# A graph network on one core: the stretch between attention and layers, with VectorE adding the input rows two tiles at a time, ScalarE zeroing the layers' sums and the rows stored in seven pieces

**Profiler page.** How to read it: one execution, slowest core, us unless ns; L and a number is a source line. 1 busy time by engine, 2 the same in 40 slices (tenths; PEclk the granted TensorE clock), 3 DMA queues, 4 the chain that set the end, 5 groups by cost and what they waited for, 6 DMA issues and landing times.

```text
span 6477.2 us, 156321 instructions
## 1 busy us (share of the span) xinstructions
PE 5172.6 (80%) x24117; PEld 4021.1 (62%) x24117; DVE 5348.0 (83%) x11689; ACT 1027.8 (16%) x3839; POOL 4646.2 (72%) x4925
## 2 busy tenths in 40 slices
PE   4677777578888888888887888886888887777777
PEld 3677776456666666666665666665666665655665
DVE  6777777868888888888887888886988888888888
ACT  3777777410000010000010000000000001000001
POOL 3777777357777767777777777776777776777776
PEclk7988999699999999999999999998999999999999
DMA  5444444143333343333343333345333334333334
GB/s 152 117 117 117 117 114 113 54 144 109 109 109 108 108 133 111 110 110 109 109 142 108 110 110 109 109 127 152 110 110 109 109 109 139 110 110 110 109 109 139
DMA packets 354303, 746.69 MB, mean 115 GB/s; under 512 B 101963, under 2 KB 198018, under 8 KB 353570
## 3 DMA queue, kind: packets, MB, share of 16 engines
q0 software_dynamic: 233136, 640.34, 35.0%
q1 hardware_dynamic: 68420, 58.67, 2.9%
q10 hardware_dynamic: 52014, 40.69, 2.0%
HBM read 686.35 MB, written 52.95 MB: 114 GB/s over the span
## 4 chain that ended last, share of the span: by engine, by line
PE 18%; issue 16%; POOL 10%; DVE 9%; DMA 5%; DVEq 4%; SPq 1%; ACT 0%; POOLq 0%; ACTq 0%
PE psum L1157 17%; POOL RING L445 10%; DMA RING<-y_table,gidx 5%; DVE onehot L773 3%; DVE BOTH L908 3%; DVE RING L908 3%; DVEq L908 1%; DVEq L244 1%; DVEq L773 1%; PE psum L1168 1%; SPq L283 1%; DMA BOTH<-in_src 0%; DVEq L901 0%; DVE tileT L926 0%; DVE BOTH L941 0%
## 5 line engine op out<-in xcount | busy, mean ns | idle before, releaser
L445 POOL DMA_INDIRECT RING<-y_table,gidx x4025 | 3806.6, 946 | 1382.5 <-issue 1051.5
L1157 PE MATMUL psum<-RING,onehot 128*128 128x256 f32 x16120 | 3918.6, 391 | 875.7 <-DVE onehot L773 318.3
L1157 PEld LDWEIGHTS psum<-RING,onehot 128*128 128x128 f32 x16120 | 2902.6, 190 | 1862.5 <-DVE onehot L773 1213.8
L773 DVE TENSOR_SCALAR onehot<-psum,loc 128x256 f32<-128x256 f32 x4160 | 1977.2, 475 | 276.0 <-PE psum L1157 221.4
L908 DVE TENSOR_TENSOR BOTH<-BOTH,psum 128x512 f32 x2496 | 1687.7, 676 | 284.5 <-PE psum L1157 282.5
L908 DVE TENSOR_TENSOR RING<-RING,psum 128x512 f32 x1664 | 1124.8, 676 | 182.6 <-PE psum L1157 179.0
L426 POOL DMA_INDIRECT RING<-att_table,gidx x832 | 790.9, 951 | 347.1 <-issue 230.6
L1065 PE MATMUL psum<-onehot,RING 128*87 128x128 f32 x4992 | 699.1, 300 | 189.2 <-DVE onehot L776 80.1
L496 ACT ACTIVATE RING<-RING 128x64 f32<-128x64 f32 x3264 | 781.5, 337 | 0.2
L1065 PEld LDWEIGHTS psum<-onehot,RING 128*87 128x87 f32 x4992 | 632.5, 173 | 238.4 <-DVE onehot L776 99.2
L810 DVE TENSOR_TENSOR BOTH<-BOTH,psum 87x384 f32 x832 | 457.4, 550 | 156.3 <-PE psum L1065 151.1
(11 more groups left out here) (175 smaller groups left out, 1344.6 us busy)
## 6 DMA issues: line engine op xcount, KB each, us to landing
horner<-y_table ACTq DMA_DIRECT2D x8320, 1.0 KB
wA<-y_table SPq DMA_DIRECT2D x8320, 1.0 KB
RING<-y_table,gidx POOLq DMA_INDIRECT x4025
y_table<-ybuf ACTq DMA_DIRECT2D x196, 128.0 KB
RING<-att_table,gidx POOLq DMA_INDIRECT x832
y_table<-ybuf SPq DMA_DIRECT2D x49, 128.0 KB
res_table<-RING SPq DMA_DIRECT2D x1, 6272.0 KB, 23.7
BOTH<-res_table SPq DMA_DIRECT2D x1, 6272.0 KB, 29.5
```

Of the source, the lines that this page charges most:

```text
L445: pool.indirect_dma_start(rows[:, t % BODY, :], None, table, bass.IndirectOffsetOnAxis(ap=gidx[:, t:t + 1], axis=0)).then_inc(rows_landed[ ...
L773: nc.vector.tensor_scalar(onehot[:, slot, :], columns, loc[:, col], None, ALU.is_equal).then_inc(onehot_ready, 1)
L1157: last = nc.tensor.matmul(agg[:, s, w * D:(w + 1) * D], onehot[:, s, w * P:(w + 1) * P], fetch[who][:, b, :] if who else rows[:, h * GROUP ...
```

**Old kernel.**

| what | before |
|---|---|
| median of 3 runs | 6477.27 us |
| the profiled execution: its time / its span | 6479.06 us / 6477.2 us |
| VectorE, TensorE, GpSimd, ScalarE busy | 83%, 80%, 72%, 16% |
| store of the result rows, from issue to landing | 23.7 us |
| 1191 to 1264 us (49 tiles copied out and added): VectorE, GpSimd, ScalarE, TensorE busy | 69.33, 34.98, 23.17, 32.56 us |
| 1264 to 1279 us (to the second normalisation): VectorE, GpSimd busy | 14.31, 11.11 us |
| 1279 to 1334 us (table of the first layer): TensorE, VectorE, ScalarE busy | 52.73, 36.63, 27.30 us |
| 1334 to 1354 us: mean busy share of the DMA engines | 0.80 |

**Task.**

```python
h = jnp.maximum(_layernorm(x, axis=-1), 0.0)            # x: 6250 nodes x 256
x = x + _L0_gnn_ref(h, W, a, edges)                     # attention over 106250 edges, 4 heads, relu at its end
h = jnp.maximum(_layernorm(x, axis=-1), 0.0)
x = x + _L1_gnn_ref(h, edges, W0, W1)                   # 5 layers
...
# inside _L1_gnn_ref, per layer k
agg = jax.ops.segment_sum(x[row] * norm, col, num_segments=n)
x = x @ W0[k].T + agg @ W1[k].T
```

**Change tried.** VectorE does the division and the addition, on two tiles at a time (128x512), and takes the statistics of the previous pair between them; the cut at zero moves into ScalarE's copy out of PSUM, now a Relu. GpSimd has no part in the stretch any more. ScalarE zeroes `SUMS[0]`, one tile after each tile that it normalises. SyncE stores the result rows in seven pieces as the tiles are added, ahead of the table's stores.

```diff
@@ sync
+            for g in range(NB):
+                sp.wait_ge(sums_taken, ((g + 1) * U + 1) // 2)
+                tiles = slice(g * U, (g + 1) * U)
+                sp.dma_start(res_table[g * U * P:(g + 1) * U * P, :].rearrange("(n p) f -> p n f", p=P), res3[:, tiles, :]).then_inc(res_sent, 16)
             send_y(0)
-            sp.dma_start(res_table.rearrange("(n p) f -> p n f", p=P), res3).then_inc(res_sent, 16)
@@ gpsimd
-            pool.wait_ge(x_again[0], 16)
-            for n in range(NT):
-                if n == HALF * PX // D:
-                    pool.wait_ge(x_again[1], 32)
-                pool.wait_ge(sums_taken, n + 1)
-                pool.tensor_tensor(res3[:, n, :], res3[:, n, :], taken(n)[:, 0:D], ALU.add).then_inc(res_ready, 1)
-            pool.memset(SUMS[0], 0.0).then_inc(acc_clear, 1)
@@ scalar
             for n in range(NT):
                 act.wait_ge(sums_tr, n + 1)
-                if n >= 5:
-                    act.wait_ge(res_ready, n - 4)
-                act.activation(taken(n)[:, 0:HD + 1], tps[:, n % 2, 0:HD + 1], ACT.Copy).then_inc(sums_out, 1)
+                if n >= 4 and n % 2 == 0:
+                    act.wait_ge(sums_taken, n // 2 - 1)
+                act.activation(taken(n)[:, 0:HD + 1], tps[:, n % 2, 0:HD + 1], ACT.Relu).then_inc(sums_out, 1)
@@ scalar, second_normalise
                     act.activation(tileS[:, u % 2, :], res3[:, bass.ds(n, 1), :], ACT.Relu, bias=shift[:, bass.ds(n, 1)],
                                    scale=rstd[:, bass.ds(n, 1)]).then_inc(x0_ready, 1)
+                    act.activation(SUMS[0][:, bass.ds(n, 1), :], iota_free[:], ACT.Copy, scale=0.0).then_inc(acc_clear, 1)
@@ vector
-            for n in range(NT):
-                dve.wait_ge(sums_out, n + 1)
-                rden = rden2[:, n % 2, :]
-                link(nc.vector.tensor_scalar(rden, taken(n)[:, D:HD], 1e-30, None, ALU.max))
-                link(nc.vector.reciprocal(rden, rden))
-                heads = taken(n)[:, 0:D].rearrange("p (h o) -> p h o", h=HEADS)
-                nc.vector.scalar_tensor_tensor(heads, heads, 0.0, rden.unsqueeze(2).broadcast_to([P, HEADS, DH]), ALU.max, ALU.mult).then_inc(sums_taken, 1)
-                if n >= 3:
-                    dve.wait_ge(res_ready, n - 2)
-                    nc.vector.bn_stats(stats[:, n - 3, :], res3[:, n - 3, :])
+            def add_attention(p):
+                tiles = slice(2 * p, min(2 * p + 2, NT))
+                count = tiles.stop - tiles.start
+                first = 2 + 2 * (p % 2)
+                got = ybuf[:, first:first + count, :]
+                rden = rden2[:, 0:count, :]
+                dve.wait_ge(sums_out, tiles.stop)
+                nc.vector.tensor_scalar(rden, got[:, :, D:HD], 1e-30, None, ALU.max).then_inc(dve_step, 1)
+                if p > 0:
+                    dve.wait_ge(sums_taken, p)
+                    row_statistics(2 * p - 2)
+                dve.wait_ge(dve_step, links[0] + 1)
+                nc.vector.reciprocal(rden, rden).then_inc(dve_step, 1)
+                if p > 0:
+                    row_statistics(2 * p - 1)
+                dve.wait_ge(dve_step, links[0] + 2)
+                heads = got[:, :, 0:D].rearrange("p u (h o) -> p u h o", h=HEADS)
+                links[0] += 2
+                link(nc.vector.tensor_tensor(heads, heads, rden.unsqueeze(3).broadcast_to([P, count, HEADS, DH]), ALU.mult))
...
+                nc.vector.tensor_tensor(res3[:, tiles, :], res3[:, tiles, :], got[:, :, 0:D], ALU.add).then_inc(sums_taken, 1)
+
+            for p in range((NT + 1) // 2):
+                add_attention(p)
...
-            dve.wait_ge(res_ready, NT)
-            for n in range(NT - 3, NT):
-                nc.vector.bn_stats(stats[:, n, :], res3[:, n, :])
```

More of the change, by code:

```diff
@@ L214, in program @@
     weighted, weighted_last, rescaled = S("weighted"), S("weighted_last"), S("rescaled")
-    sums_tr, sums_out, sums_taken, res_ready, degrees_ready, deg_in = S("sums_tr"), S("sums_out"), S("sums_taken"), S("res_ready"), S("degrees_ready"), S("deg_in")
+    sums_tr, sums_out, sums_taken, degrees_ready, deg_in = S("sums_tr"), S("sums_out"), S("sums_taken"), S("degrees_ready"), S("deg_in")
     acc_free, acc_clear = S("acc_free"), S("acc_clear")
@@ L253, in taken @@
     def taken(n):
-        return ybuf[:, 2 + n % 5, :]
+        return ybuf[:, 2 + n % 4, :]
     def all_tiles(engine, body, peel):
@@ L393, in _ @@
                         sp.wait_ge(y_sent[u], 16 * NB * k)
-                    sp.wait_ge(res_sent, 16)
+                    sp.wait_ge(res_sent, 16 * NB)
                     sp.dma_start(SUMS[(LAYERS - 1) % 2][:, 0:NT, :], res_table.rearrange("(n p) f -> p n f", p=P)).then_inc(res_in, 16)
@@ L529, in second_normalise @@
                                    scale=rstd[:, bass.ds(n, 1)]).then_inc(x0_ready, 1)
+                    act.activation(SUMS[0][:, bass.ds(n, 1), :], iota_free[:], ACT.Copy, scale=0.0).then_inc(acc_clear, 1)
             all_tiles(act, second_normalise, False)
+            act.activation(SUMS[0][:, NT, :], iota_free[:], ACT.Copy, scale=0.0).then_inc(acc_clear, 1)
             act.wait_ge(last_ready, 1)
@@ L842, in _, with row_statistics @@
                 make_onehot(t, slice(t, t + 1), iota_free[:])
-            for n in range(NT):
-                dve.wait_ge(sums_out, n + 1)
-                rden = rden2[:, n % 2, :]
-                link(nc.vector.tensor_scalar(rden, taken(n)[:, D:HD], 1e-30, None, ALU.max))
-                link(nc.vector.reciprocal(rden, rden))
-                heads = taken(n)[:, 0:D].rearrange("p (h o) -> p h o", h=HEADS)
-                nc.vector.scalar_tensor_tensor(heads, heads, 0.0, rden.unsqueeze(2).broadcast_to([P, HEADS, DH]), ALU.max, ALU.mult).then_inc(sums_taken, 1)
-                if n >= 3:
-                    dve.wait_ge(res_ready, n - 2)
-                    nc.vector.bn_stats(stats[:, n - 3, :], res3[:, n - 3, :])
+            def row_statistics(n):
+                nc.vector.bn_stats(stats[:, n, :], res3[:, n, :])
@@ new lines, in add_attention @@
+            def add_attention(p):
[17 more added lines that the diff above has]
+                link(nc.vector.tensor_tensor(heads, heads, rden.unsqueeze(3).broadcast_to([P, count, HEADS, DH]), ALU.mult))
+                if p == 0:
+                    dve.wait_ge(x_again[0], 16)
+                if 2 * p <= HALF * PX // D < tiles.stop:
+                    dve.wait_ge(x_again[1], 32)
+                nc.vector.tensor_tensor(res3[:, tiles, :], res3[:, tiles, :], got[:, :, 0:D], ALU.add).then_inc(sums_taken, 1)
@@ L853, in _ @@
+            for p in range((NT + 1) // 2):
+                add_attention(p)
+            dve.wait_ge(sums_taken, (NT + 1) // 2)
+            row_statistics(NT - 1)
             dve.wait_ge(deg_in, NT)
             nc.vector.tensor_scalar(dinv[:], degree[:], 1.0, None, ALU.max).then_inc(degrees_ready, 1)
-            dve.wait_ge(res_ready, NT)
-            for n in range(NT - 3, NT):
-                nc.vector.bn_stats(stats[:, n, :], res3[:, n, :])
             layernorm(stats)
@@ L920, in layer @@
                 if k == 1:
-                    dve.wait_ge(acc_clear, 2)
+                    dve.wait_ge(acc_clear, 1 + NT + 1)
                 def stage_x0(i):
@@ L949, in layer @@
                 if k == 1:
-                    dve.wait_ge(res_sent, 16)
+                    dve.wait_ge(res_sent, 16 * NB)
                 if k == LAYERS - 1:
```

**Effect.** About level: a run takes 0.49% less time than it did.

In the first comparison the changed kernel took 6445.36 us (median of 5 runs, 6439.87 to 6458.18) against 6477.62 us before: ratio 0.9951, 95% interval 0.9940 to 0.9961. Run once more beside the experiments, unaltered, it took 6441.94 us (6441.08 to 6442.21) against 6479.31 us: ratio 0.9942, interval 0.9926 to 0.9959. So it is faster by 32 to 37 us.

The account below looks back on a forecast made before the run. The prediction held that nothing runs beside the stretch from attention's last step to the first layer, so savings there move the end: 13 + 10.5 + 7 - 1 = 29.5 us, giving 6448 us, between 6439 and 6462.

Parts of the forecast that it names:

- The tiles: Division and addition of the 49 tiles before the layers: 73.5 us would become 60 us for 25 pairs, saving about 13 us.
- the chain across two engines: In the 49 tiles: division, addition and VectorE's small operations form one chain over GpSimd and VectorE, 73.5 us in all.
- The zeroing: After the tiles: VectorE stands still until GpSimd has zeroed the sums; without that, statistics follow about 10.5 us sooner.
- The store: First layer: SyncE's index load behind the 6272 KB store makes its step late; GpSimd's 7.28 us stall goes, saving 7 us.
- the first rows landing earlier: Start of the first layer: claimed to save nothing beyond the stall, since GpSimd issues gathers in the meantime.
- ScalarE's zeroing: Table's loop: about 0.4 us per tile barely fits 0.48 us idle, charged 1 us; setting the pace would eat 37 us.

**Why the prediction was right, and where its terms were off.**

The main cause: VectorE takes the 49 tiles two at a time (1.09 us for a tile instead of 1.50), and no zeroing on GpSimd holds it up behind them. From the first copy of attention's sums to the first normalisation it took 58.2 us instead of 87.2 us, in a stretch where nothing else runs. That the whole would be faster by about 30 us was right (6448 us forecast, 6445.4 us measured, 6441.9 us when run once more), but of its three terms two were too small, and a loss of about 6 us, which no term had, covered for about half of what they missed. So it is partly luck that the number came within 3 us in the first comparison.

- *The tiles, forecast at 13 us: too small, and for a partly wrong reason.* With the additions put back on GpSimd tile by tile, this stage was 19.3 us longer. The forecast took 2.4 us for a pair; it took 2.18 us, which for 25 pairs is 5.5 us of the 6.3 us missing. It blamed the chain across two engines. But VectorE alone, one tile at a time, needs 1.46 us for a tile, hardly less than the 1.50 us with GpSimd, and the whole then takes 17.4 us more. The pair is what pays, and mostly by fewer operations, not by filled waits: with single tiles VectorE was already busy for 57.1 of 60 us. By the timelines a pair's two small operations take 0.17 and 0.18 us, where each single tile needs two of 0.16 us (0.15 us saved for a tile), and its two wide ones take 0.67 and 0.69 us, where each single tile needs 0.43 and 0.42 us (0.17 us saved). That is 0.32 of the 0.37 us.
- *The zeroing, forecast at 10.5 us: right.* With it back on GpSimd the normalisation came 10.3 us later, and a VectorE operation of 0.17 us lasted 10.49 us beside GpSimd's 10.77 us. The Trainium skill, in "SBUF — State Buffer", section "SBUF: two separate sides", says that VectorE and GpSimd share one pair of ports that whoever starts first holds for a whole instruction, and that this concerns VectorE operations in a two-port mode, or with two inputs from SBUF against a GpSimd operation that reads it. The traces agree: the operation on the degrees ends with the zeroing (in the kernel before it shows a start 0.48 us ahead of it, while GpSimd's last addition was still running), the small one of each tile ended with GpSimd's addition (0.57 us instead of 0.16), while the statistics that began just ahead of the zeroing took their usual 0.43 us. Whether these operations ran in the two-port mode no run here shows.
- *The store, forecast at 7 us as GpSimd's stall on the full ring: too small.* With one store again the first layer took 13.8 us more. The store holds up SyncE's index load, and so the first step whose rows SyncE's queue fetches. The step that failed is to price that late step by GpSimd's stall, as if GpSimd set the layer's pace. In the first layer VectorE is slower, at 19.6 to 19.7 us for 16 steps; GpSimd's share is 15.5 gathers of 1.25 us from start to start, 19.4 us. With one store VectorE waited 13.16 us for the late step, against 1.13 us in the changed kernel, while GpSimd stalled for 7.54 us. That the first rows landing earlier save nothing beyond it was right: with one store VectorE's first addition came 4.5 us later, but that was made up before the late step.
- *What no term had: about 6 us given back.* The change shortens VectorE's program by 45 instructions ahead of the layers. With 45 tiny fills put in ahead of them, in a wait, the first layer took 1031.1 us instead of 1037.2 us: a turn of 16 steps costs 19.57 us at the old place and 19.72 us at the new one (the whole took 4.0 us less by the medians). So the first layer shows a gain of 6.1 us, near the 7 us forecast, but as a gain of 12.2 us (1043.3 to 1031.1, both at the old place) less a loss of 6.1.
- *ScalarE's zeroing, charged at 1 us: costs nothing that shows.* It takes 0.40 us beside 0.60 us of normalising, TensorE stays the pace, and the loop takes 62.5 us with or without it.

The forecast's sum was 29.5 us; the stages measured 29.0 + 1.3 + 6.1 = 36.4 us when the changed kernel was run once more.

**What to carry to other kernels.**

A loop of short operations on one engine can be bound by their number rather than by waits: here VectorE was busy for 57.1 of 60 us with single tiles, and letting one operation serve two tiles saved 17.5 us, moving work between engines 1.8 us. An operation of GpSimd that VectorE doesn't depend on can still hold VectorE for its whole length (10.49 us here); long fills belong on an engine that has slack, such as ScalarE between normalisations here. Before pricing a late transfer by one engine's stall, find which engine paces the stage at that moment: VectorE's wait of 13.16 us counted here, not GpSimd's of 7.54 us, and a delay of 4.5 us at the layer's start was made up within its first 76 us.

**What the runs showed of the hardware that was not expected.**

- The same VectorE loop, with the same work, takes 19.57 or 19.72 us for a turn, by where it lies in the program: 45 instructions earlier cost 0.15 us a turn, 0.13 of it in the wait at the turn's end (1.10 us against 0.97), and 6 us in the layer. The difference stands between the loop's branch and the instruction behind it (0.289 us against 0.167), and over eight profiles it goes with the place. With single tiles on VectorE, whose program is longer than before's, the turn took 19.70 us and the branch 0.273 us, so it is not the shorter program as such.
- GpSimd's fill holds VectorE's operation, and the profile shows it as a long operation (10.49 us for 0.17 us of work), not as idle time: VectorE looks busy in the busy shares while it stands still.
